# Local attention and top-2 experts on one core: scores taken tile by tile with the mask added in PSUM, both layer normalisations on ScalarE, gate logits in blocks of 32 tokens, and the attention stage as straight code

**Profiler page.** One profiled execution on the slowest core, in us unless ns is written; L12 is line 12 of the kernel. 1 busy time (PEld: TensorE's weight loads), 2 busy tenths in 40 slices (PEclk: granted clock), 3 DMA queues, 4 the chain that ended last, 5 costly groups with the idle time before them and its releaser, 6 DMA issues. The chain is left out here.

```text
span 2072.9 us, 75915 instructions
## 1 busy us (share of the span) xinstructions
PE 1697.0 (82%) x23312; PEld 1549.0 (75%) x23313; DVE 1387.3 (67%) x4699; ACT 954.7 (46%) x3389; POOL 1137.9 (55%) x1166
## 2 busy tenths in 40 slices
PE   2567878878777778787787777299999999999996
PEld 2466767767667777676677777289999999999996
DVE  2466888888888788888888887645444554454553
ACT  1343545445444454454545545244444444444443
POOL 0334656666556566665665666635555555555554
PEclk8787999999999999999999998599999999999998
DMA  2787677776777767767777776467777878777774
GB/s 86 96 128 135 122 130 129 134 128 134 131 124 133 128 133 128 134 131 130 125 134 132 131 125 129 137 161 162 163 161 158 162 161 162 162 158 161 159 163 78
DMA packets 247865, 283.85 MB, mean 137 GB/s; under 512 B 23962, under 2 KB 212698, under 8 KB 247537
## 3 DMA queue, kind: packets, MB, share of 16 engines
q1 hardware_dynamic: 206528, 228.02, 54.1%
q0 software_dynamic: 41280, 55.11, 17.4%
HBM read 200.36 MB, written 85.19 MB: 138 GB/s over the span
## 5 line engine op out<-in xcount | busy, mean ns | idle before, releaser
L1275 POOL DMA_INDIRECT out<-f_y,f_id x212 | 341.4, 1610 | 340.4 <-DMA out<-f_y,f_id 263.6
L1203 POOL TENSOR_TENSOR s_sb<-s_sb,rs 128x300 f32<-128x300 f32 x336 | 195.1, 581 | 456.2 <-DVE rs L967 452.6
L720 PE MATMUL pf_h<-f_xT,f_w 128*128 128x256 f32 x1696 | 385.3, 380 | 3.5 <-DMA f_w<-in_W 2.3
L619 PEld LDWEIGHTS ps_o<-pT,v_win 100*32 100x32 f32 x12544 | 148.7, 117 | 314.0 <-issue 280.2
L619 PE MATMUL ps_o<-pT,v_win 100*32 100x16 f32 x12544 | 177.3, 189 | 240.5 <-DVE oT_lo L974 167.4
L1132 ACT ACTIVATE s_sb<-s_sb,mx 128x100 f32<-128x100 f32 x784 | 290.0, 374 | 140.5 <-DVE mx L957 140.4
L720 PEld LDWEIGHTS pf_h<-f_xT,f_w 128*128 128x128 f32 x1696 | 315.0, 190 | 43.3 <-DMA f_w<-in_W 2.7
L947 DVE SCALAR_TENSOR_TENSOR s_sb<-ps_s,mask_sb 64x200 f32<-64x200 f32 (+1 forms) x672 | 266.6, 397 | 72.2 <-PE ps_s L593 65.1
L1039 DVE CAST f_hh<-f_h 128x512 fp32r<-128x512 f32 x212 | 109.0, 514 | 307.7 <-ACT f_h L1165 307.6
L593 PE MATMUL ps_s<-k_pad,q_bd 128*128 (+1 forms) x1568 | 281.5, 309 | 0.0
L1165 ACT ACTIVATE f_h<-pf_h,b_sb 128x256 f32<-128x256 f32 x424 | 178.1, 471 | 183.3 <-PE pf_h L720 102.8
(11 more groups left out here) (130 smaller groups left out, 3715.7 us busy)
## 6 DMA issues: line engine op xcount, KB each, us to landing
v_win<-v_pad SPq DMA_DIRECT2D x560, 140.0 KB
f_w<-in_W SPq DMA_DIRECT2D x106, 512.0 KB, 4.1
f_x<-slots SPq DMA_DIRECT2D x106, 272.0 KB, 2.8
x_in<-in_x SPq DMA_DIRECT2D x56, 224.0 KB
v_pad<-v_sb SPq DMA_DIRECT2D x224, 56.0 KB
x_res<-in_x SPq DMA_DIRECT2D x56, 224.0 KB
out<-x_sb SPq DMA_DIRECT2D x56, 224.0 KB
slots<-xn,pos POOLq DMA_INDIRECT x224
```

Of the source, the lines that this page charges most:

```text
L619: mm = pe.matmul(ps_o[kb % 2][D * hh:D * hh + D, :, QS * (2 * u + t):QS * (2 * u + t + 1)], v_win[0:KK, b.parity, 2 * (U0[kb // G] + u) + ...
L720: mm = pe.matmul(pf_h[2 * n.parity + half][:, k, :], f_w1[:, n.slot(4), c, P * hc:P * hc + P], f_xT[:, n.parity, c, :], start=(c == 0), st ...
L1203: pool.tensor_tensor(s_sb[:, kb, 0:n, :], s_sb[:, kb, 0:n, :], rs[:, kb, 0:n].unsqueeze(2).broadcast_to([P, n, KK]), ALU.mult).then_inc(pr ...
L1275: pool.indirect_dma_start(out, bass.IndirectOffsetOnAxis(ap=f_id[:, i.slot(4), h, :], axis=0), f_y[:, i.parity, h, :], None, compute_op=AL ...
```

**Old kernel.**

- median of three runs: 2073.43 us (2069.8 to 2082.3)
- profiled execution: its own time, span: 2074.79 us, 2072.9 us
- busy over the span: TensorE, VectorE, GpSimd, ScalarE: 1697.0, 1387.3, 1137.9, 954.7 us
- mean granted clock of TensorE: 0.942
- DMA traffic over the span: 138 GB/s
- instructions: 75915

**Reference program.**

```python
def _L0_conv_ref(x, wq, bq, wk, bk, wv, bv, wo, bo):   # x: (4, 56, 56, 256), 8 heads of 32, K = 7
    q, k, v = x @ wq.T + bq, x @ wk.T + bk, x @ wv.T + bv
    q, k, v = (to_nh(q), to_nh(k), to_nh(v))           # split into heads
    k_unf, v_unf = _unfold(k), _unfold(v)              # the 7x7 neighbours of each token, zero-padded
    logits = jnp.einsum('ndhw,ndkhw->nkhw', q, k_unf) * HEAD_DIM ** (-0.5)
    attn = jax.nn.softmax(logits, axis=1)
    out = jnp.einsum('nkhw,ndkhw->ndhw', attn, v_unf)
    ...
    return out @ wo.T + bo

def _L0_ffn_ref(x, gate_w, gate_b, W1, b1, W2, b2):    # 8 experts, hidden 512
    logits = xf @ gate_w + gate_b
    probs = jax.nn.softmax(logits, axis=-1)
    top2_vals, top2_idx = jax.lax.top_k(probs, 2)      # then y = sum of weight * (gelu(xf @ w1 + b1) @ w2 + b2)
...
x = x + _L0_conv_ref(_ln_c(x), ...)                    # layer norm over channels, eps 1e-6
t = _to_tokens(x)
t = t + _L0_ffn_ref(_ln_t(t), ...)                     # layer norm, eps 1e-5
```

**Modification.**

- The scores of a pair are taken as two matmuls, one for each tile, into 64 rows each: 64 columns of queries as weights, 100 columns of keys. Ahead of them one bf16 matmul of the identity with the mask opens the accumulation for the whole batch. The factor of the scores goes into the projection of q and its bias.
- VectorE takes the maximum straight from PSUM, and ScalarE's exponential reads PSUM and writes s_sb. ScalarE's exponential moves from the end of its body to the front. The pass of VectorE that scaled and masked is gone; a score buffer is now freed by the exponential.
- Both normalisations become an activation with scale 1/sd and offset -mean/sd on ScalarE; VectorE computes only the offset. The power for the first is issued one batch earlier on GpSimd.
- The gate logits are taken in blocks of at most 32 tokens, with one more wait on gate steps.
- All 56 bands are straight code on every engine.

```diff
...
         gb_sb = sb("gb_sb", [P, 1, E])
-        mask_sb = sb("mask_sb", [P, 1, KS, KS])
+        mask_in = sb("mask_in", [P, 1, KK])
+        mask_sb = sb("mask_sb", [P, UNITS[0], KK], BF16)
+        id_bf = sb("id_bf", [P, P], BF16)
         own_sb = sb("own_sb", [P, HG])
...
         ps_rk = ps_vy[:, 0, 0:3 * E]
-        ps_s = [psum(f"ps_s{i}", [P, UNITS[0], KS, UW]) for i in range(2)]
+        ps_s = [psum(f"ps_s{i}", [P, UNITS[0], KK]) for i in range(2)]
         ps_t = [psum(f"ps_t{i}", [P, UNITS[0], P]) for i in range(2)]
...
 
+            if total == NBANDS:
+                for c in range(-lead, total + after):
+                    body(Band(0, c, total, unroll))
+                return
             first = -(-after // unroll)
...
                 sp.dma_start(dst[:, 0], bass.AP(src.tensor, 0, [[0, P], [1, n]])).then_inc(weights_loaded, 16)
-            sp.dma_start(mask_sb[:, 0], mask).then_inc(weights_loaded, 16)
+            sp.dma_start(mask_in[:, 0], mask).then_inc(weights_loaded, 16)
             sp.dma_start(base_sb[:, 0], bass.AP(first_slot.tensor, 0, [[0, P], [1, E]])).then_inc(weights_loaded, 16)
...
             pe.wait_ge(projection_weights_low, 5)
+            pe.wait_ge(mask_cast, 3)
 
...
                                 pe.wait_ge(k_kept, count)
-                        for count in due(scores_masked, j.lin(BATS, k - 1)):
-                            pe.wait_ge(scores_masked, count)
+                        for count in due(exponentials_made, j.lin(BATS, k - 1)):
+                            pe.wait_ge(exponentials_made, count)
+                        pe.matmul(ps_s[k % 2][:, 0:UNITS[k // G]].rearrange("p u c -> p (u c)"), id_bf[:],
+                                  mask_sb[:, 0:UNITS[k // G]].rearrange("p u c -> p (u c)"), start=True, stop=False)
                         row = j.key_row(NB) * PW
...
                             pair = U0[k // G] + u
-                            keys = bass.AP(k_pad[:].tensor, row + (g * KFLAT + 2 * QS * pair), [[G * KFLAT, P], [PW, KS], [1, UW]])
-                            qs = q_bd[:, j.parity, g, 2 * pair:2 * pair + 2].rearrange("p t h q -> p (t h q)")
-                            mm = pe.matmul(ps_s[k % 2][:, u], qs, keys, start=True, stop=True)
+                            for t in range(2):
+                                keys = bass.AP(k_pad[:].tensor, row + (g * KFLAT + 2 * QS * pair + QS * t), [[G * KFLAT, P], [PW, KS], [1, KS]])
+                                qs = q_bd[:, j.parity, g, 2 * pair + t].rearrange("p h q -> p (h q)")
+                                mm = pe.matmul(ps_s[k % 2][HG * QQ * t:HG * QQ * (t + 1), u], qs, keys, start=False, stop=(u == UNITS[k // G] - 1))
                         mm.then_inc(scores_made, 1)
...
                             pe.wait_ge(ln2_turned_kept, count)
+                        for count in due(gate_steps, j.at(-3).lin(GATE, 16)):
+                            pe.wait_ge(gate_steps, count)
                         for count in due(v_kept, j.lin(1, 3)):
...
                             for c in range(G):
-                                mm = pe.matmul(ps_vy[0:HT, h, 0:E], xn2T[:, c, HT * h:HT * h + HT], gw_sb[:, c, :],
-                                               start=(c == 0), stop=(c == G - 1))
+                                for a in range(0, HT, D):
+                                    z = min(a + D, HT)
+                                    mm = pe.matmul(ps_vy[a:z, h, 0:E], xn2T[:, c, HT * h + a:HT * h + z], gw_sb[:, c, :],
+                                                   start=(c == 0), stop=(c == G - 1))
                         mm.then_inc(logits_made, 1)
...
             dve.tensor_copy(low_sb[:], low_in[:]).then_inc(projection_weights_low, 1)
+            dve.tensor_copy(mask_sb[:], mask_in[:].broadcast_to([P, UNITS[0], KK])).then_inc(mask_cast, 1)
+            dve.tensor_copy(id_bf[:], id_sb[:]).then_inc(mask_cast, 1)
+            dve.tensor_scalar(bq_sb[:], bq_sb[:], SCALE, None, ALU.mult).then_inc(mask_cast, 1)
 
...
 
-            def normalise(dst, src, mv, rsd, h, done):
-                dve.tensor_scalar(dst, src, mv[0:HT, h, 0:1], rsd[0:HT, h:h + 1], ALU.subtract, ALU.mult).then_inc(done, 1)
+            def offset(mv, inv, off, done):
+                dve.scalar_tensor_tensor(out=off[0:HT, :], in0=mv[0:HT, :, 0], scalar=-1.0, in1=inv[0:HT, :],
+                                         op0=ALU.mult, op1=ALU.mult).then_inc(done, 1)
 
...
                                       bv_sb[0:HT].broadcast_to([HT, 2, C]), ALU.add).then_inc(v_kept, 1)
-                if at in (9, 10) and o.inside:
-                    h = at - 9
+                if at == 8 and o.inside:
                     for count in due(ln2_scale, o.lin(1, 1)):
                         dve.wait_ge(ln2_scale, count)
-                    for count in due(tokens_dispatched[o.parity], o.turn(64)):
-                        dve.wait_ge(tokens_dispatched[o.parity], count)
-                    normalise(xn2[0:HT, o.parity, h, 0:C], x1_sb[0:HT, o.parity, h, :], mv2, rs2, h, ln2_done)
+                    offset(mv2, rs2, nm2, ln2_offset)
                 if at == 13 and n3.inside:
...
                                       ALU.add).then_inc(logits_kept, 1)
-                if at in (21, 22) and n3.inside:
-                    h = at - 21
+                if at == 18 and n3.inside:
                     for count in due(ln1_scale, n3.lin(1, 1)):
                         dve.wait_ge(ln1_scale, count)
-                    for count in due(ln1_turned, n3.lin(1)):
-                        dve.wait_ge(ln1_turned, count)
-                    normalise(xn[0:HT, h, :], x_in[0:HT, n3.parity, h, :], mv1, rs1, h, ln1_done)
-
+                    offset(mv1, rs1, nm1, ln1_offset)
 
...
                     gate(j, 4 * k)
-                    n, half = UNITS[k // G], HG * QQ
+                    n = UNITS[k // G]
                     if j.inside:
...
                             dve.wait_ge(scores_made, count)
-                        for count in due(probabilities_turned, j.lin(BATS, k + 1 - BATS)):
-                            dve.wait_ge(probabilities_turned, count)
-                        for t in range(2):
-                            mm = dve.scalar_tensor_tensor(
-                                out=s_sb[half * t:half * (t + 1), k, 0:n, :].rearrange("p n (r c) -> p n r c", r=KS),
-                                in0=ps_s[k % 2][half * t:half * (t + 1), 0:n, :, QS * t:QS * t + KS], scalar=SCALE,
-                                in1=mask_sb[half * t:half * (t + 1)].broadcast_to([half, n, KS, KS]), op0=ALU.mult, op1=ALU.add)
-                        mm.then_inc(scores_masked, 1)
+                        dve.tensor_reduce(mx[:, k, 0:n], ps_s[k % 2][:, 0:n], AX.X, ALU.max, negate=True).then_inc(maxima_made, 1)
                     norms(j, 4 * k + 1)
                     gate(j, 4 * k + 1)
-                    if j.inside:
-                        for count in due(scores_masked, j.lin(BATS, k + 1)):
-                            dve.wait_ge(scores_masked, count)
-                        dve.tensor_reduce(mx[:, k, 0:n], s_sb[:, k, 0:n, :], AX.X, ALU.max, negate=True).then_inc(maxima_made, 1)
                     norms(j, 4 * k + 2)
...
                 act.copy(w[0][:], w_raw[:, at]).then_inc(projection_weights_high, 1)
+            act.wait_ge(mask_cast, 3)
 
...
                 for k in range(BATS):
+                    b, kb = lag(j, k, 1)
+                    if b.inside:
+                        for count in due(maxima_made, b.lin(BATS, kb + 1)):
+                            act.wait_ge(maxima_made, count)
+                        for count in due(probabilities_turned, b.lin(BATS, kb + 1 - BATS)):
+                            act.wait_ge(probabilities_turned, count)
+                        for t in range(UNITS[kb // G]):
+                            mm = act.activation(s_sb[:, kb, t, :], ps_s[kb % 2][:, t], ACT.Exp, bias=mx[:, kb, t:t + 1],
+                                                accum_out=sm[:, kb, t:t + 1])
+                        mm.then_inc(exponentials_made, 1)
                     b, kb = lag(j, k, 4)
...
                         act.copy(pT[0:KK, kb % 2, 0:n, :], ps_t[kb % 2][0:KK, 0:n, :]).then_inc(turned_probabilities_kept, 1)
-                    n2, o = j.at(2), j.at(-2)
+                    n2, o, n3 = j.at(2), j.at(-2), j.at(3)
+                    if k == 2 and o.inside:
+                        for count in due(ln2_offset, o.lin(1, 1)):
+                            act.wait_ge(ln2_offset, count)
+                        for count in due(tokens_dispatched[o.parity], o.turn(64)):
+                            act.wait_ge(tokens_dispatched[o.parity], count)
+                        for h in range(2):
+                            act.activation(xn2[0:HT, o.parity, h, 0:C], x1_sb[0:HT, o.parity, h, :], ACT.Identity,
```

(29 more changed lines are left out.)

**Outcome.** The edit cost 4.1% of the run time.

The changed kernel took 2163.59 us (median of 4 runs, 2150.2 to 2168.42) against 2072.75 us for the kernel before: a ratio of 1.0411, 95% interval 1.0372 to 1.0451. It is slower by 4.1%, where a gain of 7.5% was forecast. The profiled execution took 2164.21 us, and the mean granted clock of TensorE fell from 0.942 to 0.901. The expert stage is as long as before (710.3 against 709.4 us from its first matmul to its last); the last copy of q, near the end of the attention stage, starts 79 us later (1324.4 against 1245.4 us).

A forecast was written before the change was run, and what follows sets the result against it. VectorE bounds the attention stage at 22.2 us a band, then TensorE at 19.4 us: 2.8 us less on each of about 56 bands, some 157 us, expert stage untouched, giving 1918 us, range 1850 to 1995.

The forecast's parts named there:

- VectorE paced the attention stage, and the change frees it: Attention stage: VectorE, busy 18.5 us a band, sets the pace; without masking and normalising it falls to about 12 us.
- The normalisations on ScalarE cost about 1.7 us of its time a band, and the waits ahead of them disappear: Attention bands: ScalarE gains four passes, about 1.7 us, and stands near 13 us; VectorE's 2.5 us of waits go.
- The two offsets are tiny, 0.3 us together: VectorE in each attention band: two tiny offsets come in, about 0.3 us.
- TensorE then takes 17.6 to 19.6 us a band, a band about 19.4 us against 22.2 before, worth 157 us: Attention stage: TensorE becomes the limit; with about 1 us of waits, 2.8 us less on each of about 56 bands.
- Scores and mask matmuls: TensorE in each band: scores by tile cost between no change and 2 us more; six mask matmuls perhaps 0.8 us.
- Straight code with fuller DMA queues was the strongest way to a loss: Attention bands: fetching raises transfers' share from 0.72 towards 0.83; kernel about 2120 us; slower by over 1%: chance 0.05.
- Freeing VectorE is worth 2.8 us a band: Attention stage: a band falls from 22.2 to 19.4 us as the limit passes from VectorE to TensorE, some 157 us altogether.

**Why the prediction was wrong.**

The prediction was 1918 us, in a range of 1850 to 1995 us; the kernel took 2163.59 us, 4.1% more than before. The main cause is the place of the second normalisation in ScalarE's order, ahead of the copy of q for which TensorE waits: moved behind that copy, with the same work, the kernel took 2088.48 us, a ratio of 1.0027 to the kernel before. That the rest of the change gained nothing either has other causes, in part open.

- **VectorE paced the attention stage, and the change frees it: right, for bands at the full clock.** Its work fell from 18.5 us a band by the prediction's count (18.2 by 9.2 bands) to 13.0 (12 forecast), and TensorE's wait for the low parts of the heads from 30.3 to 2.5 us in 200 us. With only the masking pass left out of the kernel before, its bands at 2.4 GHz fell from 21.6 to 19.0 us.
- **The normalisations on ScalarE cost about 1.7 us of its time a band, and the waits ahead of them disappear: this step failed, and it is the main cause of the outcome.** The work was undersized too, at 1.7 against 2.4 us (0.59 and 0.61 us a pass, four passes a band), but that is not what cost. Of the waits only those of the first normalisation disappeared (46.4 us in the 1000 us from 200 before, none on ScalarE). Those of the second moved and grew, from 53.5 to 153.6 us. It waits for the scatter of an earlier band, since it overwrites what the scatter reads (67.9 us), and for an offset, which VectorE makes in its own order after the power on GpSimd (85.7 us). On VectorE its waits cost that engine's own time, and TensorE never stood idle for q. On ScalarE it was put ahead of the copy of q out of PSUM, and TensorE can't project k until that copy is made: 87.9 us of waits for it in the 1000 us from 200, none before. With both normalisations back on VectorE the kernel took 2061.55 us (ratio 0.9987 against 1.0411), and with the second one left on ScalarE but moved behind the copy of q, 2088.48 us (ratio 1.0027). In that last one ScalarE still waits 106.4 us ahead of the second normalisation, but TensorE no longer waits for q at all. So the place in ScalarE's order accounts for 3.8 of the 4.1 points. The 0.4 points that stay between these two runs aren't resolved by their intervals (0.9991 to 1.0063 and 0.9947 to 1.0026).
- The Trainium skill, "PSUM — Partial Sum Buffer", section "Engine vs sequencer instructions", says that the queues of ScalarE, VectorE and GpSimd are strict FIFO. The trace agrees: the last matmul of q had ended at 880.94 us, and its copy started at 885.87 us, behind exponentials, a copy and a normalisation that had waited 2.36 us for its offset.
- **The two offsets are tiny, 0.3 us together: undersized.** They took 0.945 us each on average. The one of the second normalisation ran 1.64 us in the band read, beside GpSimd's spreading of q (1.67 us), against 0.16 us for the other. The Trainium skill, "SBUF — State Buffer", section "SBUF: two separate sides", has an exclusive lock on one pair of ports, which a VectorE instruction with two SBUF inputs and GpSimd contend for; the overlap fits it, as the offset started 0.05 us after the GpSimd operation and ended 0.02 us after it.
- **TensorE then takes 17.6 to 19.6 us a band, a band about 19.4 us against 22.2 before, worth 157 us: right for TensorE's work, wrong for the band.** The band before was oversized: 257 records of 28 a band are 9.2 bands and not nine, and the mean was 21.7 us, so that 19.4 us would have been worth some 130 us. Scores and mask matmuls measured 4.0 + 1.6 us a band against 5.0 before, with the normalisations back (38.1 us for 528 records of 56 a band, and 15.6 us for 57 batches of six a band), so 0.7 us more where 0 to 2 was forecast, though the mask alone was put at 0.8. With the normalisations back, a band at full clock took 18.9 us. But only 20 of 42 bands were such. The other 22 took 23.9 us, and the mean of 21.5 us is what the kernel before had, 21.7. That is where the gain of freeing VectorE went.
- **What stretches those bands wasn't in the sum at all.** TensorE is now the busiest engine, and it still stops, by the traces for the window of values or beside a packet of instructions, for 1.2 to 7.6 us; its granted clock then falls from 2.4 to 1.2 GHz. With the normalisations back there were 25 falls from 200 to 1200 us, and ahead of each of them, within 8 us (a stretch chosen for the count), TensorE had begun a gap over 1.2 us, while only a quarter of all instants had one. In the kernel before, only 10 of 21 falls had such a gap, and two thirds of all instants did, so a gap alone does not tell a fall. Its bands with a fall took 21.84 us and those without 21.63: there VectorE set the pace, TensorE's idle shrank from 5.0 to 4.0 us, and the clock cost almost nothing. The Trainium skill, "TensorE: Matmul & The Clock Gate", section "Terms", puts the penalty at the time in the lower state times the part of the pulses withheld, by which an estimate is 7.0 us x 1/2 = 3.5 us a band with a fall. The trace has 5.0 us between the two kinds of bands, of which 2.3 us are more idle of TensorE (4.07 against 1.80 us) and 2.7 us more busy time (19.80 against 17.10 us), 0.8 us below that estimate.
- **Straight code with fuller DMA queues was the strongest way to a loss: wrong.** The share of the DMA engines did not rise (0.65 against 0.72 from 800 to 1000 us). Straight code by itself changed nothing (2065.22 us, ratio 0.9999), and without the masking pass it was even 31 us faster than the loop (2032.64 against 2063.98 us). What made the first bands of the kernel before slow (24.5 to 27.7 us for bands 2 to 8) was not tested, nor was the changed kernel in the loop.
- **Freeing VectorE is worth 2.8 us a band: far too much.** With the masking pass left out altogether and the 140-column scores kept, straight code took 2032.64 us, 2.7% less than before. The kernel with all of the change except the normalisations has the same straight code and VectorE as free of masking, and its ratio is 0.9987 against 0.9731: the scores by tile, the mask matmuls and the gate blocks give those 2.6 points back (53 us, 0.95 us a band; scores and mask are 0.7 us of TensorE's work in that). This compares two sessions through their ratios to the kernel before, and no run parts the three from each other.

What stays open: that the stops bring the clock down is read from their order in the traces and not shown, and the two kernels in which VectorE masks don't have that order. No run kept the transfers from coming late, so the 18.9 us of a full-clock band were never reached throughout.

**What to carry to other kernels.**

Before an operation moves to another engine, price not only its work but its waits, and list what stands behind it in the new engine's order: a wait that on VectorE took only that engine's own time held TensorE for about 2 us a band on the other (87.9 us over 43 bands), and moving the same instructions to the end of the batch took nearly all of it back. When a change makes TensorE the limit, count its stops for transfers and the bands at the lower clock too; the sum of busy times gave 19.4 us where the mean, with the normalisations back on VectorE, was 21.5.

**What the runs showed of the hardware that was not expected.**

- A lower granted clock cost 0.2 us a band while VectorE was the limit and 5.0 us, with the stops ahead of it, once TensorE was (21.84 against 21.63, and 23.87 against 18.90 us).
- The attention stage of the kernel before as 56 bands of straight code (155 packets of instructions in place of 32) took no longer than with a loop of two bands, 2065.22 against 2067.38 us in the same session, though TensorE's idle put down to issue before the value matmuls grew from 7.7 to 34.6 us in 1000 us.
- An offset of two elements a partition took 1.64 us beside a GpSimd operation of 1.67 us and 0.16 us without one.
